# Factorised interaction tower on one core: another table of output columns for the sums, and the second chunk's low part split earlier

## What was changed

The sums of a batch take their quads from a table (`QUADS`) in which the four units of every batch have four different quads; each quad's rows are filled in order, independently of the others, and a unit that would cross a boundary of 32 rows moves past it. With the placement before, 12 of the 50 batches of each tile (0, 1, 4, 12, 16, 22, 24, 40, 42, 43, 44 and 49) give two of their units the same quad; the other 38 have four different ones. The fifth of the six z tiles is complete in batch 45 instead of 42, and `EARLY`, the order of the last tile's first-layer pieces, follows that. In tile 0 the low part of chunk 2 is split before the products of batch 1 instead of after them, two one-hot slices of chunk 7 move from batch 1 to batch 2, and one load of weights moves from batch 2 to batch 1.

```diff
--- before.py
+++ after.py
@@ -88,23 +88,25 @@
 NZ = -(-(PAIRS + DENSE) // P)
 
 
+
+QUADS = ("0312123001231203031220130231023102310123012301231023013201230123012301230123102301230123012301230213"
+         "0123301201230123012312300123102312300123012301230123012301231230012301320123012301230123012301231230")
+
+
 def place_sums():
 
-    free = [(t, v % 4, C * (v // 4)) for t in range(NZ) for v in range(UPT)
-            if not (t == NZ - 1 and v % 4 == 0 and C * (v // 4) < DENSE)]
-    places, rest = [], []
-    for g, gi, j in UNITS:
+    filled = [0] * 4
+    places = []
+    for (g, gi, j), quad in zip(UNITS, map(int, QUADS)):
         n = min(C, j - C * gi)
-        rest = [r for r in rest if not free or r[0][0] == free[0][0]]
-        fits = sorted((r for r in rest if r[1] >= n), key=lambda r: r[1]) if n < C else []
-        if fits:
-            (tile, quad, row), room = fits[0]
-            rest.remove(fits[0])
-        else:
-            (tile, quad, row), room = free.pop(0), C
-        places.append((tile, quad, row))
-        if room > n:
-            rest.append(((tile, quad, row + n), room - n))
+        row = filled[quad]
+        if row % D + n > D:
+            row += D - row % D
+        if quad == 0 and D * (NZ - 1) <= row < D * (NZ - 1) + DENSE:
+            row = D * (NZ - 1) + DENSE
+        filled[quad] = row + n
+        places.append((row // D, quad, row % D))
+    assert max(filled) <= D * NZ and all(len(set(QUADS[u:u + UPB])) == UPB for u in range(0, NU, UPB))
     return places
 
 
@@ -132,12 +134,12 @@
 PREPS_FIRST = 2
 PREPS = {max(4 * k - 11, 2 * k - 3 if k < 4 else 6): k for k in range(PREPS_FIRST, len(PREP_UNITS))}
 
-PREP_LOADS = {max(2 if k == 3 else 4, 4 * k - 15, k + 1 if k > 4 else 0): k for k in range(3, len(PREP_UNITS))}
+PREP_LOADS = {max(1 if k == 3 else 4, 4 * k - 15, k + 1 if k > 4 else 0): k for k in range(3, len(PREP_UNITS))}
 
 
 
 BEGIN = (1, 0)
-FIRST_TILE = ((2, 0, 0, (0, 0, 0, 1, 1, 1, 1, 1)), (7, 0, None, (1, 1, 1, 1, 1, 2, 2, 2, 2, 2)), (3, 0, 3, ()), (4, 0, 7, ()),
+FIRST_TILE = ((2, 0, 0, (0, 0, 0, 1, 1, 1, 1, 1)), (7, 0, None, (1, 1, 1, 2, 2, 2, 2, 2, 2, 2)), (3, 0, 3, ()), (4, 0, 7, ()),
               (8, 0, None, (8, 9, 9, 10, 10, 11, 11, 12, 12, 13)), (5, 0, 19, ()),
               (1, 1, None, (20, 21, 22, 22, 23, 24, 25, 25, 26, 27)), (6, 0, 28, ()), (9, 0, 31, ()),
               (7, 1, None, (32, 32, 33, 33, 34, 35, 35, 36, 37, 38)), (2, 1, 40, ()), (0, 1, 43, ()), (3, 1, 48, ()))
@@ -275,7 +277,8 @@
 OPENS_TILE = {u for u in OPENS if PLACES[u][0] not in [p[0] for p in PLACES[:u]]}
 
 
-EARLY = {b: [(m, k) for m in range(2) for k in range(NZ - 1) if b == 40 + 5 * m + k] for b in range(40, NBAT)}
+EARLY = {b: [(m, k) for m in range(2) for k in range(NZ - 1) if b == (40 + 4 * m + k if k < NZ - 2 else 48 + m)]
+         for b in range(40, NBAT)}
 
 
 def tower(nc, tables, ids, hot_ids, hot_rows, dense, w, w1, b1, w2, b2, w3, sel_in, ident_in, y):
@@ -953,10 +956,12 @@
                         if b == LAST_TABLE_BATCH + 3:
                             table_low(HOT_CHUNKS[-1])
                         for c in COMPLETE.get(b, ()):
-                            if c in MADE:
+                            if c in MADE and c != (0, 2):
                                 split_chunk(c)
                     for c, k in TAKES.get(NBAT * t + b + 1, ()):
                         one_hot_slice(c, k)
+                    if t == 0 and b == 0:
+                        split_chunk((0, 2))
                     if t == 0 and b in PREPS:
                         weights_low(PREPS[b])
```

## The program it belongs to

```python
# e: 2048 examples x 39 fields x 32 numbers, each field looked up in its own table by ids
p = e[:, ROW, :]                                # the 741 pairs i < j of fields
q = e[:, COL, :]
z = einsum('bpc,apc,bpa->bp', p, w, q)          # w: 32 x 741 x 32, one 32x32 matrix per pair
h = concatenate([z, dense_ctx], axis=1)         # 741 + 16 columns
h = maximum(h @ W_top1 + b_top1, 0)             # 757 -> 512
h = maximum(h @ W_top2 + b_top2, 0)             # 512 -> 256
y = h @ W_top3                                  # 256 -> 1
```

## Where the time went without the edit

| what | value |
|---|---|
| median of three runs | 761.44 us (761.08 to 764.19) |
| profiled execution, its own time | 762.68 us |
| its span | 760.8 us |
| TensorE matmuls, busy | 711.1 us, 93% |
| VectorE, busy | 610.1 us, 80% |
| GpSimd, busy | 411.7 us, 54% |
| ScalarE, busy | 104.5 us, 14% |
| chain that ended last | TensorE 81%, VectorE 8%, issue 4%, DMA 3% |
| sums, line 614, all 1600 records | 263.0 us busy |

### One profiled run, no edit

How to read it: one execution, slowest core, us unless ns; L and a number is a source line. 1 busy time by engine, 2 the same in 40 slices (tenths; PEclk the granted TensorE clock), 3 DMA queues, 4 the chain that set the end, 5 groups by cost and what they waited for, 6 DMA issues and landing times.

```text
span 760.8 us, 10920 instructions
## 1 busy us (share of the span) xinstructions
PE 711.1 (93%) x4202; PEld 285.7 (38%) x4202; DVE 610.1 (80%) x773; ACT 104.5 (14%) x186; POOL 411.7 (54%) x424
## 2 busy tenths in 40 slices
PE   0778888798999999999999999999999999999998
PEld 0233233333334444443434444444334434343343
DVE  3675798899989997998879987998879877788640
ACT  3413301111110100110110101011010101011002
POOL 5777546577776565667656555667655566000000
PEclk9787999999999999999999999999999999999999
DMA  7633987869868382739675472747656373553100
GB/s 205 192 115 87 321 314 235 312 217 307 288 212 289 112 264 75 243 72 307 179 243 184 143 259 64 234 117 243 226 185 233 100 253 88 167 174 105 69 0 0
DMA packets 72271, 141.40 MB, mean 186 GB/s; under 512 B 13829, under 2 KB 23704, under 8 KB 72092
## 3 DMA queue, kind: packets, MB, share of 16 engines
q1 hardware_dynamic: 48796, 116.86, 44.4%
q0 software_dynamic: 13440, 6.91, 6.6%
q10 hardware_dynamic: 9984, 16.94, 6.3%
HBM read 109.66 MB, written 31.00 MB: 185 GB/s over the span
## 4 chain that ended last, share of the span: by engine, by line
PE 81%; DVE 8%; issue 4%; DMA 3%; POOL 2%; ACT 1%; ACTq 0%; SPq 0%; DVEq 0%
PE z_ps L614 26%; PE u_ps L590 26%; PE t_ps L553 10%; PE m_ps L627 8%; DVE prod L911 5%; PE m_ps L629 3%; POOL e_rows L419 2%; DVE one_hot L899 2%; PE t_ps L534 2%; PE u_ps L649 1%; DMA e<-scratch 1%; PE u_ps L658 1%; PE m_ps L631 1%; PE t_ps L641 1%; PE m_ps L641 1%
## 5 line engine op out<-in xcount | busy, mean ns | idle before, releaser
L911 DVE TENSOR_TENSOR prod<-u_ps,eT 128x1024 f32<-128x1024 f32 x400 | 469.6, 1216 | 93.6 <-PE u_ps L590 92.7
L419 POOL DMA_INDIRECT e_rows<-in_tbl_dram,idx x420 | 411.5, 980 | 234.9 <-DVE prod L911 109.5
L590 PE MATMUL u_ps<-e,w 128*128 128x512 f32 x800 | 254.9, 433 | 17.8 <-DVE prod L911 12.9
L614 PE MATMUL z_ps<-prod,sel 128*32 128x512 f32 x1600 | 263.0, 613 | 0.0
L590 PEld LDWEIGHTS u_ps<-e,w 128*128 128x128 f32 x800 | 133.7, 190 | 159.8 <-DVE prod L911 75.8
L553 PE MATMUL t_ps<-one_hot,tb 125*32 125x512 bf16 x1344 | 134.1, 394 | 10.2 <-DVE one_hot L899 8.7
L899 DVE TENSOR_SCALAR one_hot<-hot_idx,row 125x512 bf16<-125x512 f16 (+2 forms) x296 | 108.2, 421 | 13.7 <-PE t_ps L553 11.9
L614 PEld LDWEIGHTS z_ps<-prod,sel 128*32 128x32 f32 x1600 | 43.6, 108 | 137.4 <-issue 111.1
L553 PEld LDWEIGHTS t_ps<-one_hot,tb 125*32 125x32 bf16 x1344 | 48.8, 98 | 91.5 <-issue 59.4
L627 PE MATMUL m_ps<-zT,w1s 128*128 128x512 f32 x144 | 73.5, 592 | 0.0
L717 ACT CAST parts<-t_ps 128x512 fp32r<-128x512 f32 (+1 forms) x40 | 23.5, 587 | 216.1 <-PE t_ps L553 125.1
(11 more groups left out here) (52 smaller groups left out, 124.1 us busy)
## 6 DMA issues: line engine op xcount, KB each, us to landing
w<-w_rows SPq DMA_DIRECT2D x100, 512.0 KB
e<-scratch SPq DMA_DIRECT2D x62, 512.0 KB, 5.8
scratch<-parts SPq DMA_DIRECT2D x62, 256.0 KB
w_rows<-h ACTq DMA_DIRECT2D x48, 256.0 KB
e_rows<-in_tbl_dram,idx POOLq DMA_INDIRECT x420
hot_idx<-hot SPq DMA_DIRECT2D x12, 512.0 KB
h<-in_w_dram ACTq DMA_DIRECT2D x12, 256.0 KB, 4.8
e<-scratch SPq DMA_DIRECT2D x8, 384.0 KB
```

The lines of the kernel that those rows point to most:

```text
L419: pool.indirect_dma_start(e_rows[:, r, n, D * q:D * q + D], None, tables[f], bass.IndirectOffsetOnAxis(ap=idx[:, t, f * TPG + n:f * TPG + ...
L590: last = nc.tensor.matmul(u_ps[:, s % 2, place, :], w4[:, p % WR, (u % PW) * P:(u % PW + 1) * P], e4[:, E4_SLOT[g], j - C * g, :], start=T ...
L614: last = nc.tensor.matmul(z_ps[D * quad:D * quad + D, z % 2, :], sel[:, D - 1 - row:2 * D - 1 - row], prod[:, (NS * t + n) % PR, place, :] ...
L911: nc.vector.tensor_tensor(prod[:, s % PR, :, :], u_ps[:, s % 2, :, :], e, ALU.mult).then_inc(s_mul, 1)
```

## A guess before measuring

The prediction took TensorE to bound tiles 1 to 3, with VectorE near its limit and fuller in tile 0's last 65 us. It summed 24 + 3 + 2 = 29 us of gain, so 732 us, within 723 to 742.

## Timing with the edit

Run time went down by 3.2%.

The changed kernel takes 737.09 us, the median of four runs (735.91 to 739.08), against 761.45 us: a ratio of 0.9675, 95% interval 0.9657 to 0.9693. That is 24.4 us less. The profiled execution took 739.08 us (span 737.2 us) and is the slowest of the four, whose spans run from 734.1 to 737.2 us. The profiled execution of before, 762.68 us, is also slower than its median, so differences between the two traces (23.6 us in all) are close to the measured gain but not the same thing.

What follows compares the result with a forecast made beforehand.

Steps and rivals of the forecast that it cites:

- The cause: Sums of a batch: different quads run side by side; a sum whose quad is taken waits, costing 0.84 us a batch.
- Tiles 1 to 3: 36 times 0.84, or 30 us, from unshared quads where TensorE bounds the kernel; 24 us left after an allowance for VectorE.
- 2 us a tile: In tiles 1 to 3, taken off the quads' gain for stretches in which VectorE now decides.
- Tile 0: VectorE, busy 61.63 of the last 65 us, takes most of the quads' gain: 3 us, plus 2 us from chunk 2's split.
- 3 us of the 10: In tile 0, 12 unshared batches would give 10 us; most is lost as VectorE is fuller than TensorE, leaving 3 us.
- The earlier split: Tile 0, chunk 2 split ahead of two products: removes TensorE's 2.12 us of idling, counted as 2 us.
- The way to no gain: VectorE limits almost everywhere and batch 1's products delay the start by 2.34 us: near 763 us; within 0.5% had chance 0.03.

## Looking back

### Why the prediction came out high by a sixth on the gain

**The cause was right.** The prediction held that sums with different quads run side by side and that a sum whose quad is taken waits, which costs 0.84 us a batch. That is what was measured: a batch of four sums takes 1.83 us when two share a quad and 0.99 us when none do. The change took the sharing out of 12 batches in each of four tiles, and the busy time of the sums fell from 263.0 to 222.9 us, where 48 times 0.84 is 40.3. Putting it back in six other batches per tile, with all else as in the changed kernel, cost 15.8 us, where 18 times 0.84 is 15.1. With the table of quads alone and the split of chunk 2 put back the kernel took 0.9694 of the time of before, with the whole change 0.9675. So the removed sharing is the main cause of the 24.4 us. By the Trainium skill, "TensorEngine Tiling (Array Packing)", section Key Properties, different tiles of the array work independently and can load weights and multiply in parallel. The traces here agree, with 0.99 us for four sums on four tiles of 32 columns and 1.83 us where two of the four share one.

**Tiles 1 to 3: 24 us forecast, 22.9 us seen.** The forecast took 36 times 0.84, or 30 us, and gave 2 us a tile to VectorE. The traces of before and after give 7.4, 6.5 and 8.9 us, and that of the quads alone 21.6 us in all. The difference lies in tile 1, which took 161.8 us behind the wait in batch 48 that is told below, and 163.0 us with the quads alone, where that wait was absent. The loss to VectorE is real. At the start of tile 2 it is busy 13.00 of 13.00 us, and with the one-hot comparisons of tiles 1 to 3 cut to half of their columns these tiles took 4.6 us less, though part of that is more than the change had left missing. Another 1.3 us was no VectorE matter: in batch 17 of tiles 1 and 2 three look-up matmuls in one quad used to run in the shadow of the slow sums, and stand in the open now. The prediction had not seen that. The 2 us a tile were a round allowance, so it is partly luck that the sum came so close.

**Tile 0: 5 us forecast, 0.7 us seen in the profiled execution. This is the step that failed.** The prediction counted 3 us of the 10 for the quads and 2 us for the earlier split of chunk 2, and named VectorE as what limits tile 0. It read this from the last 65 us of tile 0, where at most five of the twelve shared batches lie. For batches 30 to 36 VectorE as the limit holds: six shared batches put back there cost 1.6 us, not 5.0. But it took VectorE for the only limit. The trace after shows 8.5 us gained by batch 19, then 5.8 us of waiting for a chunk to come back from DRAM (2.2 us before); then 7.3 us gained by batch 48, and there 4.1 us of waiting for rows gathered by GpSimd. The gather needed last was issued at 222.0 us against 218.7 before. GpSimd's busy share of 54% hid this. Up to its 96th gather it often waits for earlier ones to land, up to 3.2 us each; from the 97th to the 144th it issues one every 1.32 us, where 0.94 us busy and 0.30 us between two already make 1.24. TensorE set neither pace.

How much tile 0 gives in a typical run is open. The profiled execution of after is the slowest of its four. The measured 24.4 us less the 22.9 of the other tiles leaves an estimated 1.5 us, and by that estimate 3.5 of the 4.6 us that the prediction was too high lie in tile 0. With the quads alone, in the fastest of four executions, tile 1 started 5.0 us sooner than before, without a wait in batch 48; 1.8 us of that was gained ahead of the first batch, and 3.2 us is close to the 3 forecast for the quads. The three traces that hold both the new quads and the earlier split, and leave the gathers as they were, all wait in batch 48, for 4.1, 4.6 and 3.4 us.

**The earlier split: 2 us forecast.** The prediction counted the 2.12 us that TensorE had idled for the split of chunk 2. That wait went as said, and with only the split moved, and the old quads, batch 2 of tile 0 started 5.1 us sooner (4.1 without what was gained ahead of batch 0), more than forecast. That kernel took 1.8 us less than before (ratio 0.9976, 0.9963 to 0.9989). Beside the new quads no gain of its own could be resolved: 0.9675 with it against 0.9694 without, with overlapping intervals.

**The way to no gain** was that VectorE takes over almost everywhere and that the products behind the split hold up the start. VectorE took 14% of the chain after, against 8% before, not most of it, and the start came sooner.

What also stays open is what the gathers cost in the median. With GpSimd freed of the wait for landings from the 65th gather on instead of the 97th, the wait in batch 48 was gone and the kernel took 735.08 us, ratio 0.9655 (0.9627 to 0.9682), not separated from the changed kernel.

### What to carry to other kernels

When narrow matmuls use 32 output columns each, look at the record groups of one batch in the chain: if some batches of the same count take nearly twice the time, see which columns they write, and deal the columns so that all matmuls of a batch differ; to part only neighbours is not enough. Before adding up such savings, look for the engine that does not follow: a producer paced by landings or by its own issuing (here GpSimd's gathers) keeps its own time however fast the consumer becomes. A busy share well below 100% can be its full pace: here 0.94 us busy in every 1.24. Compare the issue time of the item needed last with the time at which the consumer would now come.

### What the runs showed of the hardware that was not expected

The distance of the sharing does not matter. With two equal quads at the second and fourth place, or the first and last, a batch took 1.90 to 1.91 us by its records; with neighbours, as in batch 22 of tile 3 before the change, 1.91:

```profile
650.31 1.91 PE L614 MATMUL z_ps<-prod,sel 128*32 128x512 f32 x8
```

A wait can cost more than its length. After TensorE's 4.13 us of idle time in batch 48 it came back at the lower of its two clocks, 1.2 GHz. Busy time by stretch of the changed kernel:

```profile
222.00:228.20 6.20, 1.90 (x11) 0.47 (x11) 2.57 (x3) 0.00 (x0) 4.68 (x6) 0.85 0.90 329
228.20:232.80 4.60, 4.58 (x16) 2.10 (x16) 2.60 (x3) 1.07 (x2) 3.69 (x4) 0.50 0.29 88
```

The granted clock is 0.50 from 228.2 to 232.8 us, and batch 49 took 3.85 us, against 2.10 us in the kernel with the quads alone, which did not idle there and stayed at 1.00. So this wait cost 1.75 us on top. Of that 1.26 us came back: batches 0 to 6 of tile 1 took 24.89 us here and 26.15 with the quads alone. The clock did not fall every time. In the kernel with six shared batches TensorE idled 3.35 us at the same place, stayed at 1.00, and batch 49 took 2.10 us:

```profile
228.70:231.20 2.50, 2.42 (x16) 1.22 (x16) 1.29 (x2) 1.07 (x2) 1.89 (x2) 1.00 0.28 88
```

The Trainium skill, "TensorE: Matmul & The Clock Gate", section "Part 1: The HAM clock gate", says that the throttled state is the default and that activity releases it. The rows agree: the clock is at half behind the idle time and back at 1.00 from 236.9 to 243.6 us, where TensorE is busy throughout.
